# Statistics and halves of x ahead of the K tile, in a gated linear-attention layer

**Trace summary.** The page is one execution under the profiler, slowest core; times in us unless marked ns, Lnnn a source line. Parts: engine busy times, 40 slices in busy tenths (PEclk is TensorE's granted clock), DMA queues, the critical chain, the costliest instruction groups (busy, mean ns, idle before and its releaser), DMA issues.

```text
span 481.5 us, 5803 instructions
## 1 busy us (share of the span) xinstructions
PE 437.3 (91%) x2078; PEld 201.0 (42%) x2078; DVE 264.2 (55%) x435; ACT 206.2 (43%) x386; POOL 175.5 (36%) x206
## 2 busy tenths in 40 slices
PE   1758778878799999999999999999999999999996
PEld 1323333434345444444444444444444444444442
DVE  5787996788844889685534520143451114354216
ACT  3565475744545566586234433103533410444310
POOL 2296896778724233551600028040003604000400
PEclk9988999989989999999999999999999999999999
DMA  8733140800042022202310000031000005000002
GB/s 266 248 142 133 44 130 2 226 15 1 3 172 88 2 87 88 87 2 88 116 59 1 0 1 0 1 131 44 1 1 1 0 1 157 20 0 0 1 0 87
DMA packets 15436, 29.48 MB, mean 61 GB/s; under 512 B 1712, under 2 KB 1712, under 8 KB 15408
## 3 DMA queue, kind: packets, MB, share of 16 engines
q1 hardware_dynamic: 15408, 29.12, 18.4%
HBM read 24.92 MB, written 4.19 MB: 60 GB/s over the span
## 4 chain that ended last, share of the span: by engine, by line
PE 78%; DVE 10%; POOL 5%; issue 4%; ACT 2%; DMA 1%; DVEq 0%; POOLq 0%; ACTq 0%
PE ring_b L1118 31%; PE ring_a L1118 29%; PE ring_b L1187 8%; PE ring_b L1188 8%; DVE bn L705 1%; DVE msum L821 1%; POOL work L444 1%; DVE work L837 1%; POOL work L443 1%; DVE x_in L711 1%; DVE fu L854 1%; PE turn L1086 1%; POOL krn L446 1%; POOL rstd L425 1%; DVE wi_lo L765 1%
## 5 line engine op out<-in xcount | busy, mean ns | idle before, releaser
L610 ACT ACTIVATE work<-ring_a,ngs 128x512 f32<-128x512 f32 x48 | 33.0, 688 | 114.6 <-PE ring_a L1118 114.6
L1187 PE MATMUL ring_b<-wd,fu 128*128 128x512 bf16 x192 | 72.8, 379 | 0.9 <-ACT wd L563 0.9
L1118 PE MATMUL ring_b<-xt_hi,wu 128*128 128x512 f16 x192 | 72.8, 379 | 0.0
L1118 PE MATMUL ring_b<-xt_lo,wu 128*128 128x512 f16 x192 | 72.8, 379 | 0.0
L1188 PE MATMUL ring_b<-wd,fu 128*128 128x512 bf16 x192 | 72.8, 379 | 0.0
L1118 PE MATMUL ring_a<-xt_lo,wg 128*128 128x512 f16 x192 | 72.8, 379 | 0.0
L1118 PE MATMUL ring_a<-xt_hi,wg 128*128 128x512 f16 x192 | 72.7, 379 | 0.0
L926 DVE TENSOR_TENSOR fu<-work,fu 128x512 f16<-128x512 f32 x36 | 24.9, 692 | 63.8 <-ACT fu L616 63.8
L961 DVE TENSOR_TENSOR raw<-ring_b,ds_row 128x512 f32<-128x512 f32 x16 | 10.9, 690 | 70.3 <-PE ring_b L1188 70.2
L1118 PE MATMUL ring_b<-fu 128*128 128x512 f16 x192 | 49.1, 411 | 0.0
L920 DVE SCALAR_TENSOR_TENSOR work<-ring_b,nus,work 128x512 f32<-128x512 f32 x48 | 35.8, 746 | 16.7 <-PE ring_b L1118 16.7
(11 more groups left out here) (132 smaller groups left out, 798.2 us busy)
## 6 DMA issues: line engine op xcount, KB each, us to landing
x_in<-x SPq DMA_DIRECT2D x16, 256.0 KB, 3.0
raw<-x SPq DMA_DIRECT2D x16, 256.0 KB, 2.7
out<-yy SPq DMA_DIRECT2D x16, 256.0 KB, 2.1
raw<-gate_w SPq DMA_DIRECT2D x3, 1024.0 KB, 5.3
raw<-up_w SPq DMA_DIRECT2D x3, 1024.0 KB, 7.6
raw<-down_w SPq DMA_DIRECT2D x3, 1024.0 KB, 5.2
raw<-w_qk_t SPq DMA_DIRECT2D x4, 256.0 KB, 4.8
raw<-w_qk_t SPq DMA_DIRECT2D x1, 1024.0 KB, 5.4
```

What stands on the lines that cost most here:

```text
L610: nc.scalar.activation(silu_g[:, n % 2, :], ring_a[a % NA][:, :], ACT.Silu, scale=ngs[:, i:i + 1])\
L1118: last = pe.matmul(dst, lhs, rhs, start=start and n == 0, stop=stop and n == len(terms) - 1)
L1187: pe.matmul(dst[:, :], fu_hi[:, i, c:c + P], wd[:, i, :], start=(i == 0), stop=False)
```

**Starting point.**

| | before |
|---|---|
| time, median of 3 (lowest to highest) | 484.1 us (483.31 to 485.43) |
| the profiled execution: time, span | 483.32 us, 481.5 us |
| mean granted TensorE clock | 0.980 |
| TensorE busy | 437.3 us (91%), 2078 matmuls |
| DVE, ScalarE, GpSimd busy | 264.2, 206.2, 175.5 us |
| TensorE busy, 20 to 120 us | 78.4 us of 100 |
| TensorE busy, 220 to 400 us | 180.0 us of 180 |

**Task.**

```python
xn = _layernorm(x)                               # x: 2 x 1024 x 512, float32
Q, K, V = split(einsum('bsd,ed->bse', xn, W_in) + b_in)
Q, K = rope(Q, D // 2), rope(K, D // 2)
A = sum(feature_map(K) * V, axis=-2)             # feature_map: each row over its norm
s = einsum('bsd,ed->bse', A[:, None, :] * Q, W_out) + b_out + xn
gate = silu((xn @ fp8(gate_w)) * gate_scale)     # 512 x 1536; fp8(w) is w rounded
up = (xn @ fp8(up_w)) * up_scale                 # to float8_e4m3fn and back
g = silu(((gate * up) @ fp8(down_w)) * down_scale)
out = x + s * g
```

**Modification.** In each K step DVE takes the statistics of tile t + 4 and normalises tile t + 3 ahead of the bias and scale of the K tile (`take_k`), and adds the K tile before (`add_k`) ahead of the low half; GpSimd makes its low halves ahead of the rotation. ScalarE takes the high half of the K tile behind the transposes' evacuation. The K steps round 8 weight blocks in place of 12, and the other four move to the lists behind. The squares of the K weights stand apart, and their sum over partitions stands between the first two transposes; the Q weights are squared, summed and split two steps sooner, ahead of the scale of feed-forward piece 0. No operation is added or left out.

```diff
--- before.py
+++ after.py
@@ -49,15 +49,15 @@
 NKH = 4
 LAG = 3
 
-ROUND_K = [0, 0] + [1] * 12 + [0, 0]
-ROUND_POST = [4]
-ROUND_GU = [2] + [1] * 11
+ROUND_K = [0] * 4 + [1] * 8 + [0] * 4
+ROUND_POST = [5]
+ROUND_GU = [2, 2, 2] + [1] * 9
 ROUND_Q = [1] * KC
-ROUND_END = [3]
+ROUND_END = [4]
 ROUND = ROUND_K + ROUND_POST + ROUND_GU + ROUND_Q + ROUND_END
-UP_K = [0] + [1] * 12 + [0, 0, 1]
-UP_POST = [2, 1, 1, 1]
-UP_GU = [1] * 11 + [0]
+UP_K = [0] * 3 + [1] * 8 + [0] * 4 + [1]
+UP_POST = [2, 1, 1, 2]
+UP_GU = [2, 2] + [1] * 10
 UP_Q = [1] * KC
 UP_END = [3]
 UP = UP_K + UP_POST + UP_GU + UP_Q + UP_END
@@ -257,8 +257,8 @@
         dve_done = sem("dve_done")
         pool_done = sem("pool_done")
 
-        SUMS = ["k", "f0", "q", "tokens", "a", "f1", "f2", "o"]
-        SQUARES = ["k", "f0", "q", "f1", "f2", "o"]
+        SUMS = ["k", "q", "f0", "tokens", "a", "f1", "f2", "o"]
+        SQUARES = ["k", "q", "f0", "f1", "f2", "o"]
         SC = {"k": 0, "q": 1, "o": 2, "f0": 3, "f1": 4, "f2": 5, "y0": 6, "y1": 7}
         BQ_COL = PIECE[("q", 0)] + 1
 
@@ -497,9 +497,9 @@
             for t in range(NT):
                 if t + TPC < NT:
                     rsqrt_var(t + TPC)
-                rotate_k(t)
                 if t + LAG < NT and low_by_pool(t + LAG):
                     xn_low(t + LAG)
+                rotate_k(t)
             rotate_q(0)
             for j in range(NCH):
                 if j == 0:
@@ -642,26 +642,26 @@
                 nc.scalar.activation(gg[:, t % TPC, :], gg[:, t % TPC, :], ACT.Silu, scale=-1.0).then_inc(g_ready, 1)
 
             xn_high(0)
-            xn_high(1)
             sum_squares("k", 0)
             sum_squares("k", 1)
+            xn_high(1)
             evacuate_turned(0)
+            weight_high("k")
             evacuate_turned(1)
-            weight_high("k")
             xn_high(2)
             for t in range(NT):
                 if t + LAG < NT:
                     xn_high(t + LAG)
-                if t:
-                    k_high(t - 1)
                 square_k(t)
                 if t + 2 < NT:
                     evacuate_turned(t + 2)
+                if t:
+                    k_high(t - 1)
                 scale_up(blocks_of(UP, t))
-                if 7 <= t < 7 + KC:
-                    sum_squares("q", t - 7)
-                if t in (13, 14):
-                    weight_high("q", 2 * (t - 13), 2 * (t - 12))
+                if 5 <= t < 5 + KC:
+                    sum_squares("q", t - 5)
+                if t in (11, 12):
+                    weight_high("q", 2 * (t - 11), 2 * (t - 10))
             k_high(NT - 1)
             for m in range(KC):
                 take_q(0, m)
@@ -717,15 +717,13 @@
                 dve.tensor_tensor(xn_hl[:, t % NX, 1, :], x_in[:, t % TPC, :], xn_hl[:, t % NX, 0, :], ALU.subtract)\
                     .then_inc(xn_lo_ready, 1)
 
-            def k_squares():
+            def k_square(k):
 
                 hi, _ = split_of("k")
-                for k in range(2, KC):
-                    wait_raw(dve, ("k", 0), k)
-                    w = raw_of(("k", 0))[:, k, :]
-                    n = done(dve.scalar_tensor_tensor(hi[:, k, :], w, 1.0, w, ALU.mult, ALU.mult,
-                                                      accum_out=ssq[:, 0, k:k + 1]))
-                dve.wait_ge(dve_done, n)
+                wait_raw(dve, ("k", 0), k)
+                w = raw_of(("k", 0))[:, k, :]
+                return done(dve.scalar_tensor_tensor(hi[:, k, :], w, 1.0, w, ALU.mult, ALU.mult,
+                                                     accum_out=ssq[:, 0, k:k + 1]))
 
             def add_squares(name):
 
@@ -754,8 +752,7 @@
                 take_sums(r, kind, 0.5, TINY)
                 root_power(r)
                 then(dve.tensor_scalar(scl[:, c:c + 1], r[:, 0:1], ROOT_OFFSET, 2.0 ** 15, ALU.mult, ALU.mult))
-                n = dve.reciprocal(inv[:, c:c + 1], scl[:, c:c + 1]).then_inc(scale_ready, 1)
-                return n
+                dve.reciprocal(inv[:, c:c + 1], scl[:, c:c + 1]).then_inc(scale_ready, 1)
 
             def weight_low(kind, k0=0, k1=KC):
                 hi, lo = split_of(kind)
@@ -984,43 +981,45 @@
             normalise(0)
             statistics(1)
             xn_low(0)
+            k_square(2)
             normalise(1)
-            k_squares()
+            squared = k_square(3)
+            dve.wait_ge(dve_done, squared)
+            add_squares("k")
             xn_low(1)
-            add_squares("k")
             statistics(2)
             piece_scale("k")
+            normalise(2)
             weight_low("k")
-            normalise(2)
             statistics(3)
             xn_low(2)
             for t in range(NT):
                 if t == TPB + LAG:
                     take_gram(0)
+                if t + TPC < NT:
+                    statistics(t + TPC)
                 if t + LAG < NT:
                     normalise(t + LAG)
                 take_k(t)
-                if t + TPC < NT:
-                    statistics(t + TPC)
+                if t:
+                    add_k(t - 1)
                 if t + LAG < NT and not low_by_pool(t + LAG):
                     xn_low(t + LAG)
                 if t:
-                    add_k(t - 1)
                     k_low(t - 1)
                 quantise(blocks_of(ROUND, t))
                 if t == 4:
                     row_scales()
-                if t == 10:
-                    add_squares("f0")
+                if t == 9:
+                    add_squares("q")
                 if t == 11:
-                    add_squares("q")
-                if t == 12:
-                    ffn_scale(0)
-                if t == 13:
                     piece_scale("q")
                     q_bound()
-                if t in (14, 15):
-                    weight_low("q", 2 * (t - 14), 2 * (t - 13))
+                    add_squares("f0")
+                if t in (12, 13):
+                    weight_low("q", 2 * (t - 12), 2 * (t - 11))
+                if t == 13:
+                    ffn_scale(0)
             add_k(NT - 1)
             k_low(NT - 1)
             quantise(blocks_of(ROUND, NT))
@@ -1205,18 +1204,18 @@
                     products(dst[:, :], terms).then_inc(b_full, 1)
 
             transposes(0)
+            sum_partitions("k")
             transposes(1)
-            sum_partitions("k")
             for t in range(NT):
                 k_tile(t)
                 if t + 2 < NT:
                     transposes(t + 2)
                 if t >= LAG:
                     gram(t - LAG)
-                if t == 11:
+                if t == 10:
+                    sum_partitions("q")
+                if t == 12:
                     sum_partitions("f0")
-                if t == 12:
-                    sum_partitions("q")
             for m in range(KC):
                 query(0, m)
                 if m < LAG:
```

**After the run.** The edit saved 3.6% of the run time.

The changed kernel took 467.45 us (467.03 to 467.75), the kernel before in the same comparison 484.76 us: 17.3 us less, a ratio of 0.9644 with an interval of 0.9614 to 0.9674. The span of the profiled execution fell from 481.5 to 465.2 us, and the mean granted clock rose from 0.980 to 0.989. One execution of a later run, at a granted clock of 0.661, took 665.13 us; it is left out, and that run's only trace with it.

What follows compares the result with a forecast made beforehand. No engine was full in the K steps; a loop through GpSimd set them. Gains 12.1 + 2.7 + 1 = 15.8 us, less 4, 1 and 2, net 8.8 us: 475.3 us, between 468 and 481.5.

Steps and rivals of the forecast that it cites:

- K's weights: Start of the kernel: the changed handling of K's weights may give 1 us.
- four waits 12.1: K steps: four TensorE waits, 12.1 us together, most every second step, come from the loop through GpSimd and go.
- GpSimd as the next limit: K steps: GpSimd's work per step plus gaps stays near 6.3 us and limits next; 4 us taken off the gain.
- a late x tile: Step 7: gate piece 1's load waits for a block rounded there and holds x tile 13 behind it, perhaps 1 us lost.
- Q's weights split sooner: Q's weights are split two steps sooner, removing about 2.7 us of waits for low weights.
- later rounding: First chunk's gate and up tiles: last up weights rounded a step later, one more block behind the queries; about 2 us lost.
- loop through GpSimd: K steps: GpSimd idles 3.88 us for statistics behind take_k, rotates, then makes the low half that TensorE's transposes need.
- could add some: Beyond the 15.8 us of summed gains, a steadier clock could add some; no size given.
- Four blocks out of the K steps: K steps: four blocks of rounding, 0.69 + 1.02 us each, leave; 6.8 us less DVE work.

**Why the prediction had the direction and missed the size.**

The main cause: GpSimd made the low half of every second x tile (what its float16 high half leaves over) behind the rotation of a K tile, and TensorE's next transposes of x waited for it. With ScalarE's order as before, the kernel took 464.14 us with the low half ahead of the rotation and 476.94 us with it behind; with DVE's order as before too, 464.70 and 481.47 us. The low half needs nothing that this rotation makes. In the kernel before, the last thing that the low half of x tile 11 needs, the tile's high half from ScalarE, was there at 73.55 us:

```profile
72.92 0.63 ACT L522 ACTIVATE fu<-x_in 128x512 f16<-128x512 f32 x1 [0.28 <-DVE x_in L711]
```

GpSimd began the low half at 83.86 us, 10.3 us later, behind its wait for the next tile's statistics and the rotation. The Trainium skill, in "PSUM — Partial Sum Buffer", section "Engine vs sequencer instructions", says that GpSimd's queue is strictly first in, first out; the trace agrees, with the low half starting 0.09 us after the rotation's last instruction, at 83.86 us.

The prediction gave 475.3 us, between 468 and 481.5, and the kernel took 467.45 us: a gain of 17.3 us in place of 8.8. Its sum, laid beside the ends of the same pieces of work in the two traces:

| stretch | forecast, us | in the traces, us |
|---|---|---|
| to the end of K tile 0 (K's weights) | 1 | 1.4 |
| K tile 0 to K tile 4 | nothing | 7.0 |
| K tile 4 to K tile 12 (four waits 12.1, less 4 for GpSimd as the next limit, less 1 for a late x tile) | 7.1 | 3.1 |
| K tile 12 to the first up tile (Q's weights split sooner) | 2.7 | 6.5 |
| from there to the end (later rounding) | -2 | -1.75 |
| sum | 8.8 | 16.3 |

- **The loop through GpSimd was seen, and is the cause.** Its description as a loop that starts with the late statistics was half wrong. Taking GpSimd's swap back, with DVE's new order kept, turns 464.14 into 476.94 us; taking DVE's new order back, with the swap kept, leaves 464.70. GpSimd's waits for the statistics were mostly an effect: the swap alone cut them from 19.0 to 7.3 us.
- **The step that failed: "waits of this kind are the four of 12.1 us together".** The sum took its waits from one line of TensorE's list and so put the first four K tiles at nothing. The same list had two more lines ahead of the same transposes:

```profile
PE turn L1086 <- ACT xt_lo L528: 6.6, 3, 3.2
...
PE turn L1086 <- POOL fu L430: 4.4, 1, 4.4
```

The 4.4 us name GpSimd's low half outright (x tile 5), and the longest wait of the other line, 3.2 us, stands just before it. K tile 0 to K tile 4 took 26.1 us before and 19.1 after, 7.0 us that no term of the sum held. The swap on GpSimd alone does most of it: with all three orders as before this stretch took 26.3 us, with GpSimd's alone new 20.0.
- **Where the sum did look, it promised too much.** From K tile 4 to K tile 12 it had 7.1 us, and 3.1 came. That GpSimd would become the next limit, near 6.3 us a step, was close: K tiles 5 to 10 take 6.56 us each in place of 7.95, and 6.54 and 6.59 us in the two runs without ScalarE's new order, while TensorE's own work in a step is some 5.6 us. GpSimd is busy 18.26 us of 20 there, but DVE too can be (19.56 us with ScalarE's order as before), so which of them sets the step isn't shown. The swap alone won 6.9 us in this stretch (59.4 us with all orders as before, 52.6 with GpSimd's alone new), and ScalarE's new order gave 4.5 us back (53.6 us without it, 58.1 with it).
- **Q's earlier split: 2.7 us forecast, 6.5 in the traces.** With Q's schedule alone put back the changed kernel takes 474.11 us, 6.7 more: a wait of 2.4 us for the low weights, one of 2.3 us for the sums in K step 12, and the first query tile at half clock, which the prediction had only as "could add some". In the kernel before the granted clock was 0.54 between 133 and 135 us, and that tile's twelve matmuls took 4.29 us up to the next group; in the changed one they take 2.59.
- **Four blocks out of the K steps: 6.8 us of DVE's work, worth 2.3 us.** With the rounding lists alone put back the kernel takes 469.79 us. The first up tile then ends 4.5 us later, a gain of the shorter lists that the sum put at nothing, and the rest takes 1.75 us less.
- **What was to go back.** The later rounding was put at 2 us; from the end of the first up tile the changed kernel takes 327.07 us against 325.31, and 325.31 again with the lists put back: 1.75 us. The late x tile 13 (1 us) did not happen: DVE shows no wait for x in the K steps. K's weights at the start were put at 1 us, and K tile 0 ends 1.4 us sooner.
- **What nobody forecast: one part of the change costs time.** ScalarE now makes K's high half behind the square and the evacuation, and DVE waits 17.3 us for it in 14 waits. With that order alone put back the kernel takes 464.14 us, 3.3 less, and the clock between 80 and 100 us is 1.00 in place of 0.83.

The total was off by a factor of two, and it would have been off by more had the misses not partly cancelled: too much in the settled K steps, too little in the first ones and at the queries.

The effects don't add up: 14.0 us for the three orders (ScalarE's loss of 3.3 is in it), 6.7 for Q and 2.3 for the lists are more than the 17.3 us measured. That a wait which one part leaves covers what another would have won fits this, but no run shows it.

**What to carry to other kernels.**

On an engine that works through its queue in order, look for work that another engine waits for and that stands behind work nobody wants yet; swapping the two here was worth 13 to 17 us and left the work the same. When waits ahead of one instruction are summed, take all of its lines, whatever releaser each names, and look at the first rounds of a loop as well as at a settled one. Price a change stretch by stretch, and lay each stretch beside the trace: here a total that came out at half of the gain hid a term that was twice too large, one less than half as large as it should have been and one that was missing.

**What the runs showed of the hardware that was not expected.**

Waits of the same length don't always cost TensorE its clock. In the kernel before, twelve `gram` matmuls took 4.28 us (to the next group's first) behind waits of 4.35, 3.50 and 2.65 us, where a granted clock of 0.50 to 0.59 is shown, but 2.59 us at 1.00 behind waits of 3.31 and 2.66 us. Clock loss was therefore no fixed price per wait here; it is read from the rows of each run.

Two DVE operations of one kind and shape spread quite differently. These are the K tile's scale and bias, which reads one operand from PSUM and one from SBUF, and the add to K's sum, which reads two tiles from SBUF, both in the kernel before (views of one line: shortest, median and longest in ns):

```profile
L837 DVE SCALAR_TENSOR_TENSOR work<-ring_a,inv,bk_row x16: 737/744/751, 20.5 to 125.9; 128x512 f32<-128x512 f32 x16
```

```profile
L849 DVE SCALAR_TENSOR_TENSOR k_sum<-work,krn,k_sum x14: 739/750/1644, 31.8 to 131.7; 128x512 f32<-128x512 f32 x14
```

The first stays within 0.737 to 0.751 us; the second takes up to 1.64 us. In the kernel before, the add and the K tile's low half (L854, which reads two SBUF tiles too) were slow six times, 1.21 to 1.64 us, and each of the six began while GpSimd was at a rotation or at a low half; none of the other 24, at most 0.753 us, did. In the changed kernel nine of the eleven low halves that began so were slow (1.07 to 1.32 us), and none of the five others. The Trainium skill, in "SBUF — State Buffer", section "SBUF: two separate sides", says that a DVE operation with two SBUF inputs and a GpSimd operation that reads SBUF lock each other out of one shared port pair, and that the one that starts first keeps it for its whole instruction; these rows agree, and no run here took GpSimd's work away to show it alone.
